# Graph network on one core: the re-adds of one group of counts interleaved with the accumulation of the next

**Profile.** One profiled execution on the slowest core, in us unless ns is written; L12 is line 12 of the kernel. 1 busy time (PEld: TensorE's weight loads), 2 busy tenths in 40 slices (PEclk: granted clock), 3 DMA queues, 4 the chain that ended last, 5 costly groups with the idle time before them and its releaser, 6 DMA issues.

```text
span 1222.4 us, 21993 instructions
## 1 busy us (share of the span) xinstructions
PE 1130.9 (93%) x4560; PEld 718.9 (59%) x4561; DVE 897.9 (73%) x2268; ACT 749.1 (61%) x1738; POOL 599.8 (49%) x605
## 2 busy tenths in 40 slices
PE   1798889999999999999986999999999999999997
PEld 0465645555568778778874555555555555555557
DVE  9999986766644422233466988999899899998957
ACT  3555456666642221130036988888888888898876
POOL 2687788885000000000014677777777777777730
PEclk9989989999999999999987999999999999999999
DMA  7212111110001110010044777777778778787763
GB/s 255 68 34 48 12 13 11 11 12 8 0 3 35 43 35 2 1 43 28 25 176 119 166 189 180 181 189 182 181 185 186 179 187 185 182 190 180 179 138 109
DMA packets 49789, 126.92 MB, mean 104 GB/s; under 512 B 10125, under 2 KB 16597, under 8 KB 49485
## 3 DMA queue, kind: packets, MB, share of 16 engines
q0 software_dynamic: 33408, 99.40, 36.1%
q1 hardware_dynamic: 16330, 26.85, 6.4%
HBM read 66.88 MB, written 10.92 MB: 64 GB/s over the span
## 4 chain that ended last, share of the span: by engine, by line
PE 51%; DMA 13%; DVE 12%; issue 10%; POOL 7%; ACT 4%; POOLq 1%; ACTq 0%; DVEq 0%
DMA agg<-sums_sb 13%; PE ps L1347 11%; PE ps L1236 9%; PE ps L1304 9%; DVE spread L952 6%; PE ps L1311 6%; POOL hid L537 3%; PE ps L1435 3%; PE ps L1436 3%; PE ps L1422 3%; POOL rows L492 2%; PE ps L1255 1%; POOL rec_f L529 1%; PE ps L1227 1%; PE ps L1420 1%
## 5 line engine op out<-in xcount | busy, mean ns | idle before, releaser
L492 POOL DMA_INDIRECT rows<-node_rows,gather_idx x184 | 195.0, 1060 | 74.9 <-POOL gather_idx L487 36.7
L1422 PE MATMUL ps<-WF,hid 128*128 128x512 f32 x552 | 194.7, 461 | 0.0
L1436 PE MATMUL ps<-msg,hot 128*128 128x512 f32 x368 | 187.8, 592 | 0.0
L1435 PE MATMUL ps<-msg,hot 128*128 128x512 f32 x368 | 187.7, 591 | 0.0
L761 ACT ACTIVATE msg<-msg,rec 128x128 f32<-128x128 f32 x552 | 178.9, 387 | 5.4 <-DVE msg L1148 5.4
L663 ACT ACTIVATE AT_r<-ps 128x512 f32 (+1 forms) x276 | 125.3, 527 | 70.8 <-PE ps L1311 70.8
L541 POOL MEMSET agg<- 128x5120 f32 x1 | 4.4, 4366 | 325.7 <-PE ps L1236 325.7
L1347 PE MATMUL ps<-GN,AT_r 128*128 128x512 f32 x600 | 143.2, 393 | 3.5 <-DVE GN L935 3.5
L505 POOL DMA_DIRECT2D agg<-sums_sb x92 | 91.8, 998 | 90.9 <-DMA agg<-sums_sb 79.3
L1422 PEld LDWEIGHTS ps<-WF,hid 128*128 128x128 f32 x552 | 106.8, 194 | 43.1 <-issue 30.2
L478 POOL DMA_INDIRECT edge_slots<-erec_b,row_i x96 | 117.2, 1220 | 29.3 <-issue 29.3
(11 more groups left out here) (218 smaller groups left out, 2061.3 us busy)
## 6 DMA issues: line engine op xcount, KB each, us to landing
agg<-sums_sb POOLq DMA_DIRECT2D x92, 512.0 KB, 4.8
x_in<-in_x SPq DMA_DIRECT2D x18, 256.0 KB, 4.0
raw<-in_L_gnn_Ws_neigh SPq DMA_DIRECT2D x3, 1024.0 KB, 6.8
edge_slots<-pads SPq DMA_DIRECT2D x8, 368.0 KB, 10.0
rec<-edge_slots SPq DMA_DIRECT2D x1, 2944.0 KB, 10.0
rows<-node_rows,gather_idx POOLq DMA_INDIRECT x184, 3.7
node_rows<-TAB SPq DMA_DIRECT2D x10, 256.0 KB, 2.7
out<-X SPq DMA_DIRECT2D x9, 256.0 KB
```

The lines of the kernel that those rows point to most:

```text
L492: pool.indirect_dma_start(out=rows[:, h, k, :], out_offset=None, in_=table[:, :], in_offset=bass.IndirectOffsetOnAxis(ap=gather_idx[:, h, ...
L1422: last = mm(ps[:, 2 + k % 2, :], hid[:, h, h_part, k * P:(k + 1) * P], WF[:, w_part, :, :], start=False, stop=(j == 2))
L1435: mm(ps[:, bank, :], own, msg[:, k, M_SA:M_SA + 4, :], start=first, stop=last_k)
L1436: mm(ps[:, bank + 1, :], own, msg[:, k, M_SA + 4:M_ALL, :], start=first, stop=last_k).then_inc(s["edges_summed"], 1)
```

**Starting point.**

| what | before |
|---|---|
| time, median of 3 | 1224.06 us |
| time of the profiled execution | 1224.09 us |
| span of the profiled execution | 1222.4 us |
| first and last re-add start | 159.7 and 351.5 us |
| TensorE busy over the span | 93% |
| accumulation matmuls (L1304), busy | 117.6 us, x552 |
| re-add matmuls (L1311), busy | 97.6 us, x276 |
| copies to `AT` (L663), busy, and idle before them | 125.3 us, 70.8 us |
| one-hots of 1280 columns (L1017), busy | 109.0 us, x184 |

**Computes.**

```python
deg = jax.ops.segment_sum(jnp.ones_like(dst, dtype=x.dtype), dst, num_segments=n)
inv_deg = (1.0 / jnp.clip(deg, 1.0))[:, None]
h = x
for l in range(n_layers):
    neigh = jax.ops.segment_sum(h[src], dst, num_segments=n) * inv_deg
    h = h @ Ws_self[l] + neigh @ Ws_neigh[l] + bs[l]
    if l != n_layers - 1:
        h = jax.nn.relu(h)
return h
```

**Modification.** The accumulation of the first group is taken out to the front. From then on, each re-add of group g is followed by one slice of the first accumulation tile of group g+1, which goes to the other half of PSUM; the second tile of g+1 follows after the three pairs. The increment of a semaphore that nobody waits for, which stood between the wait for ScalarE's store and the re-add and carried the wait, is gone, so that the re-add carries it. The register load for four groups still stands ahead of the first of their re-adds. The last group's re-adds have no accumulation between them.

```diff
+            def count_tile(g, h, k, slices):
+
+                for a, z in slices:
+                    last = mm(psf[:, 1536 * (h % 2) + a:1536 * (h % 2) + z], oh_own[:, h, k, :], oh_dst[:, h, k, a:z],
+                              start=(k == 0), stop=False)
+                return last
+
             def count_group(g, h, counts, same):
 
-                u = h % 2
-                for k in range(GT):
-                    pe.wait_ge(s["one_hots"], 2 * (g * GT + k + 1))
-                    for a, z in COUNT_SLICES:
-                        last = mm(psf[:, 1536 * u + a:1536 * u + z], oh_own[:, h, k, :], oh_dst[:, h, k, a:z],
-                                  start=(k == 0), stop=False)
-                last.then_inc(s["group_counted"], 1)
+                is_last = isinstance(g, int) and g == G - 1
+                u, n = h % 2, (h + 1) % 4
                 b = one_of_four(nc.tensor, loaded, g, h)
+                if not is_last:
+                    pe.wait_ge(s["one_hots"], 2 * GT * (g + 1) + 2)
                 for i, (a, z) in enumerate(COUNT_SLICES):
                     atleast(pe, s["counts_stored"], NS * (g - 1) + i + 1 if not isinstance(g, int) or g else 0)
-                    pe.sem_inc(s["pe_turns"], 1)
                     mm(psf[:, 1536 * u + a:1536 * u + z], same, counts[:, bass.ds(b * NP + a, z - a)],
                        start=False, stop=True).then_inc(s["group_summed"], 1)
+                    if not is_last:
+                        count_tile(g + 1, n, 0, COUNT_SLICES[i:i + 1])
+                if not is_last:
+                    for k in range(1, GT):
+                        pe.wait_ge(s["one_hots"], 2 * GT * (g + 1) + 2 * k + 2)
+                        last = count_tile(g + 1, n, k, COUNT_SLICES)
+                    last.then_inc(s["group_counted"], 1)
+
+            def first_group():
+                for k in range(GT):
+                    pe.wait_ge(s["one_hots"], 2 * k + 2)
+                    last = count_tile(0, 0, k, COUNT_SLICES)
+                last.then_inc(s["group_counted"], 1)
...
+                first_group()
                 over_fours(pe, G, lambda g, h: count_group(g, h, AT_rounded, ident_r[:, :]))
```

More of the change, by code:

```diff
@@ L299, in gnn_resnorm @@
             "g_done", "own_ready", "own_copied", "dense_ready", "mean_ready", "dense_step", "h_ready", "z_ready", "x_turned", "xt_copied", "var_ready", "std_ready", "x1_ready", "table_ready", "table_copied",
-            "table_written", "prep", "staged_f", "f_turned", "ft_copied", "hid_ready", "turns", "pe_turns",
+            "table_written", "prep", "staged_f", "f_turned", "ft_copied", "hid_ready", "turns",
             "hid_abs", "hid_exp", "hid_ln", "hid_done", "w_ready", "msg_ready", "dot_step", "dot_begun", "act_turns", "hid_full", "hid_hi", "rec_hi",
```

**Predicted.** The prediction took the counts stage to be bounded by TensorE and its issue; 0.30 us recovered in each of 92 groups gives 27.6 us, and 1224.1 - 27.6 = 1196.5, about 1197 us, with 1184 to 1215 in 8 of 10 cases.

**Effect.** Run time went down by 1.6%.

| | before | after |
|---|---|---|
| time, median | 1224.18 us (4 runs) | 1204.62 us (4 runs, 1203.09 to 1207.18) |
| ratio to before | | 0.9844, 95% interval 0.9825 to 0.9864 |
| time of the profiled execution | 1224.09 us | 1204.29 us |
| its span | 1222.4 us | 1202.6 us |
| first to last re-add start | 159.7 to 351.5: 191.8 us | 160.0 to 331.5: 171.5 us |

The kernel got faster by 1.6%. The two traces put all of it in the counts stage: it begins at the same time, it is 20.3 us shorter, and what follows takes as long as before. The granted clock is at its upper level (2.4 GHz) on both sides, so TensorE's clock has no part in it.

The account below looks back on a forecast made before the run.

Parts of the forecast that it names:

- TensorE's issue at the re-adds, not its streaming, was the loss: Counts stage: about 0.43 us a group lost at the re-adds, which start 0.38, 0.36 and 0.23 us apart.
- the stage's gain would arrive whole at the end: After the counts stage: degrees and first means wait for the whole matrix, so the end moves by the same 27.6 us.
- the interleaving, with a product of fixed address behind each re-add, would be what covers the issue: Counts stage: each pair streams 0.43 us, longer than the 0.37 us of issuing one re-add, whose next address is computed meanwhile.
- the dropped steps: Counts stage, TensorE's sequencer: the change drops three semaphore steps a group; no separate gain was given.
- the other two engines have room: Counts stage: VectorE busy 32.4 and ScalarE 32.5 of 50 us, about 1.35 us a group.
- 0.30 of the 0.43 us a group would come back (27.6 us): Counts stage: of 0.43 us lost a group, 0.30 us is recovered over 92 groups, 27.6 us.
- the size of what stays: Counts stage: part of the register load and the loop's turn stays unrecovered, once in four groups.
- the 1.65 of streaming that the prediction started from: Counts stage: nine products of 3840 columns at the layers' pace stream 1.65 us a group, against 2.08 us measured.
- The way to a slower kernel: Counts stage: pairs stall for ScalarE's store, 0.1 us more a group, 1233 us; slower by over 0.2% with chance 0.08.

**Why the prediction was right in its direction and too large in its size.**

Predicted were 1197 us, 27.6 us less than before; measured were 1204.62 us, 19.6 less. The main cause of the gain is the removed semaphore step, not the interleaving. With the step taken away alone the kernel took 1207.59 us against 1223.61, 16.0 of the 19.6 us that the whole change brought; with the interleaving alone it took 1219.92 us, 3.7 us less; the kernel before with a second step added took 1252.40 against 1225.09 us, 27.3 us more.

How a step of 51 ns does that can be read from TensorE's sequencer. The view of single lines has these rows, the first of the kernel before, the others of the kernel after (durations ns min/median/max, first and last start):

```profile
L1310 PEldq EVENT_SEMAPHORE  x275: 51/51/51, 159.0 to 351.2; - x138
```

```profile
L61 PEldq COMPARE_BRANCH  x21: 79/218/242, 174.0 to 324.3; - x21
```

```profile
L330 PEldq TENSOR_LOAD <-blocks_before x23: 300/303/353, 158.5 to 324.5; - x23
L330 PEldq FUSED_REGOPS  x23: 146/157/157, 158.9 to 324.8; - x23
```

The first row is the step, L61 the loop's turn, L330 the register load. In the single instructions of the middle of the stage, the operation that carries the wait starts 0.037 us after the end of ScalarE's store where it had to wait. From it to the re-add's load, medians of second and third re-adds are 0.246 to 0.256 us in the kernel before and 0.095 to 0.106 us in it with the step taken away: ahead of an address the step holds the sequencer 0.15 us, three times as long as the trace counts it busy. Only then is the address computed, and only after that can the load be issued. With re-adds that read a fixed block, so that the product itself follows the step, the load starts 0.076 us after the step's start, and the kernel before took 1204.12 us. So in the kernel before, once the first store had come, the re-adds went one after the other at 0.33 to 0.37 us each while they stream for 0.22. The sequencer left the wait only 0.45 to 0.55 us ahead of the first of them, too late to work out the second and third while the accumulation streamed. The Trainium skill, page "Perfetto Trace Analysis", section "Per-engine timelines", says of an instruction that the sequencer executes itself that the profile shows only its execution, that it pushes its semaphore update afterwards, and that only then the next one is fetched. The trace agrees that there is such a hidden stretch, with 51 ns shown and 0.15 us until an address operation starts; ahead of a product it is only 0.025 us (0.076 less 0.051), and that difference the measurement has to decide.

The loop takes four groups a pass; the first three are plain, and the seam, with the loop's turn and the register load, follows the fourth. Where the time of a plain group sat is seen in TensorE's loads of the kernel before (start, length, instruction; idle before it): the third re-add of a group, then the whole of the next.

```profile
306.33 0.19 PEld L1311 LDWEIGHTS ps<-AT_r,ident_r 128*128 128x128 f32 x1 [0.18 <-issue]
306.56 0.87 PEld L1304 LDWEIGHTS ps<-oh_dst,oh_own 128*128 128x128 bf16 x6
307.61 0.19 PEld L1311 LDWEIGHTS ps<-AT_r,ident_r 128*128 128x128 f32 x1 [0.17 <-issue]
307.98 0.19 PEld L1311 LDWEIGHTS ps<-AT_r,ident_r 128*128 128x128 f32 x1 [0.19 <-issue]
308.38 0.19 PEld L1311 LDWEIGHTS ps<-AT_r,ident_r 128*128 128x128 f32 x1 [0.21 <-issue]
308.60 0.87 PEld L1304 LDWEIGHTS ps<-oh_dst,oh_own 128*128 128x128 bf16 x6
```

As medians of plain groups, from a third re-add's load to the next group's first it is 1.21 to 1.29 us before and 1.21 to 1.26 us with the step taken away: the accumulation streams alike in both. From the first re-add's load to the third's it is 0.63 to 0.75 us before and 0.44 to 0.56 us without the step. So the loss of a plain group lay at its second and third re-add.

Point by point:

- That TensorE's issue at the re-adds, not its streaming, was the loss, and that the stage's gain would arrive whole at the end: right, on the condition that a wait stands ahead of that issue, for without one the same issue was covered (third point). The stage got 20.3 us shorter and the span 19.8 us.
- That the interleaving, with a product of fixed address behind each re-add, would be what covers the issue: wrong as the main cause. It covers the second and third re-add of a group, but not the first, and with the step left in place it brought 3.7 us. The prediction named the dropped steps but gave them no price of their own. That the time came out between the predicted 1184 and 1215 us is partly luck: by the interleaving alone it would have been 1219.92 us.
- That the other two engines have room: true of busy time (1.35 us a group), but it missed a chain of latency. In the plain groups of before ScalarE's first copy starts 0.76 to 0.83 us after the first re-add's load and takes 0.60; 0.04 us after its end the sequencer leaves the wait, and 0.45 to 0.55 us later the next group's first load starts: 1.91 to 1.96 us. These always add up to a group; that the sequencer stood waiting for the store shows in the 0.04 us. That the wait matters is shown by a run: with step and address kept, but re-adds that read a matrix ScalarE doesn't write and so wait for no store, the kernel took 1200.53 us, and its plain groups lasted 1.68 to 1.81 us. In the kernel after the last part of the chain is 0.24 to 0.31 us, and the plain groups last 1.71 to 1.76.
- That 0.30 of the 0.43 us a group would come back (27.6 us): mis-sized. It was 20.3 / 92 = 0.22 us. The step that failed is the size of what stays. It was to be 0.13 us a group, for part of the register load and of the loop's turn; 0.21 us stayed (1.86 us a group against the 1.65 of streaming that the prediction started from). Of it 0.16 us is the seam, a quarter of its 0.63 us, of which nothing was recovered: a loop pass's fourth group was 0.6 us longer than the others before and is 0.63 us longer after, some 14 us of the stage. The rest is the plain groups, 1.71 to 1.76 us long and not 1.65, the pace of the layers' products. So the seam and the streaming both took more than the prediction gave them. With register load and address taken out of the kernel after it took 1192.97 us, and every group 1.71 us.
- The way to a slower kernel, pairs that stall for ScalarE's store because the accumulation doesn't cover it in one block: the stall is real but small. In the plain groups of the kernel after the sequencer leaves the wait of each re-add 0.04 us after that slice's store, so it does stand there; but these groups are at most 0.05 us longer than the 1.71 us of the kernel with fixed block and no register load. With the interleaving but the step left in place the fourth group took 2.70 us in place of 2.55 (without the step, 2.35); that isn't this stall, as the stores were done 1.0 us before the sequencer came to the wait behind the seam, but issue with fewer products queued ahead of it.

The diff meant to put the wait at the re-add itself. In the trace the wait is carried by the first register operation of the re-add's address, so the address is still worked out only after ScalarE's store.

What stays open: whether turn and register load could be drawn apart, so that each is covered, wasn't tried. Why the step holds back an address by 0.15 us and a product's load by 0.076 us, no run shows.

**What to carry to other kernels.**

Where an engine stands at a wait and idle "issue" follows, count the instructions of its sequencer between the wait and the work, not the busy time of the work: here one semaphore step without a reader, between a wait and an address and 276 times in the stage, cost 16 us of 1224. The same step and address cost next to nothing where no wait stood ahead of them and the engine had work queued. And an engine with 35% idle time can still set the pace by the latency of one round through it, which busy shares don't show.

**What the runs showed of the hardware that was not expected.**

- A semaphore step on TensorE's sequencer is 51 ns busy in the trace but holds a following register operation for 0.15 us, and a following product's load for 0.076 us, both from its start; a second step moved the loads of a group's second and third re-add from 0.37 to 0.52 us apart.
- The loop's turn (a branch of 0.22 us) was covered by queued products in the kernel after with the address and the register load taken out: every group lasted 1.71 us. Together with the register load (0.30 us, and 0.16 us to take it apart) and the address it left TensorE 0.77 us without a load.
